# Gathering and transposing the 64-row tiles of two successive experts together, with a side buffer for the second

**Profiler page.** One profiled execution on the slowest core, in us unless ns is written; L12 is line 12 of the kernel. 1 busy time (PEld: TensorE's weight loads), 2 busy tenths in 40 slices (PEclk: granted clock), 3 DMA queues, 4 the chain that ended last, 5 costly groups with the idle time before them and its releaser, 6 DMA issues. The chain is left out here.

```text
span 1039.9 us, 17956 instructions
## 1 busy us (share of the span) xinstructions
PE 1014.6 (98%) x5630; PEld 890.8 (86%) x5634; DVE 712.1 (68%) x1406; ACT 556.0 (53%) x1030; POOL 450.2 (43%) x424
## 2 busy tenths in 40 slices
PE   7899999999999989999999999999999999999996
PEld 4688788788888879999989999888998889998985
DVE  5767457356787775777777777776777777777651
ACT  5763354442235554566655655565656655656652
POOL 2202002001032654666456665556566556665523
PEclk9999999999999998999999999999999999999999
DMA  8201200101225875787777877777788767787735
GB/s 307 105 1 41 102 1 31 52 1 71 94 82 179 219 172 135 181 181 198 181 189 188 176 184 184 184 187 182 169 181 212 168 166 206 169 178 189 197 87 68
DMA packets 84403, 150.70 MB, mean 145 GB/s; under 512 B 8288, under 2 KB 43360, under 8 KB 84352
## 3 DMA queue, kind: packets, MB, share of 16 engines
q0 software_dynamic: 26000, 61.23, 30.3%
q1 hardware_dynamic: 57776, 87.77, 26.3%
q10 hardware_dynamic: 576, 1.05, 0.3%
HBM read 113.71 MB, written 36.31 MB: 144 GB/s over the span
## 5 line engine op out<-in xcount | busy, mean ns | idle before, releaser
L591 POOL DMA_INDIRECT out<-ys,add_idx x115 | 257.1, 2236 | 208.9 <-ACT ys L938 183.3
L1584 PE MATMUL bank<-eT,e_full 128*128 128x448 f32 (+1 forms) x512 | 184.8, 361 | 4.8 <-issue 4.8
L1586 PE MATMUL bank<-eT,e_full 128*128 128x448 f32 (+1 forms) x512 | 181.9, 355 | 0.0
L1585 PE MATMUL bank<-eT,e_full 128*128 128x448 f32 (+1 forms) x512 | 181.7, 355 | 0.0
L582 POOL DMA_INDIRECT eg<-xn_rows,idx x128 | 135.2, 1056 | 67.2 <-issue 28.6
L1585 PE MATMUL bank<-e_down,ehT 128*128 128x512 f32 (+1 forms) x288 | 112.9, 392 | 0.0
L1584 PE MATMUL bank<-e_down,ehT 128*128 128x512 f32 (+1 forms) x288 | 112.5, 391 | 0.0
L1586 PE MATMUL bank<-e_down,ehT 128*128 128x512 f32 (+1 forms) x288 | 112.5, 391 | 0.0
L951 ACT ACTIVATE eh<-bank 128x448 f32<-128x448 f32 (+1 forms) x64 | 33.5, 523 | 145.2 <-PE bank L1586 145.2
L1584 PEld LDWEIGHTS bank<-eT,e_full 128*128 128x128 f32 x512 | 97.1, 190 | 10.5 <-issue 5.3
L1585 PEld LDWEIGHTS bank<-eT,e_full 128*128 128x128 f32 x512 | 97.3, 190 | 5.1
(11 more groups left out here) (228 smaller groups left out, 2273.9 us busy)
## 6 DMA issues: line engine op xcount, KB each, us to landing
raw<-in_L_ffn_w_gate SPq DMA_DIRECT2D x32, 704.0 KB, 5.7
raw<-in_L_ffn_w_up SPq DMA_DIRECT2D x32, 704.0 KB, 4.4
raw<-in_L_ffn_w_down SPq DMA_DIRECT2D x32, 512.0 KB, 4.4
raw<-in_L_ffn_w_down SPq DMA_DIRECT2D x32, 192.0 KB, 4.7
out<-x_sb SPq DMA_DIRECT2D x16, 256.0 KB, 2.0
xn_rows<-xn SPq DMA_DIRECT2D x14, 256.0 KB, 2.0
x_sb<-in_x SPq DMA_DIRECT2D x3, 1024.0 KB, 10.0
ctx_sb<-in_ctx SPq DMA_DIRECT2D x4, 512.0 KB, 4.4
```

The lines of the kernel that those rows point to most:

```text
L591: pool.indirect_dma_start(out=out_rows, in_=ys[j][0:rows, :], in_offset=None, out_offset=bass.IndirectOffsetOnAxis(ap=add_of(q, j)[0:rows, ...
L1584: pe.matmul(ps, lhs[0], rhs[0], start=start, stop=False)
L1585: pe.matmul(ps, lhs[0], rhs[1], start=False, stop=False)
L1586: return pe.matmul(ps, lhs[1], rhs[0], start=False, stop=stop)
```

**Timings so far.**

- time, median of 3 runs: 1040.39 us (1039.71 to 1043.23)
- the profiled execution's own time: 1041.64 us
- its span in the trace: 1039.9 us
- PE (matmul) busy: 1014.6 us, 98%
- PEld (weight load) busy: 890.8 us, 86%
- DVE (VectorE) busy: 712.1 us, 68%
- ACT (ScalarE) busy: 556.0 us, 53%
- POOL (GpSimd) busy: 450.2 us, 43%
- TensorE clock granted, mean: 0.994 of full

**Reference program.**

```python
x = x + tanh(g_xattn[0]) * attention(layernorm(x), ctx, Wq, bq, Wk, bk)
x2d = layernorm(x)                                   # 2048 x 512
scores = softmax(x2d @ wg_router.T)                  # 2048 x 32
topk_w, topk_idx = top_k(scores, 6); topk_w /= sum(topk_w)
# rows of expert e, in order of token, at most C = 2 * (T * 6 // 32) = 768
xe[e] = x2d[tokens of e]
g = xe @ w_gate; u = xe @ w_up                       # 512 -> 352
ye = (silu(g) * u) @ w_down                          # 352 -> 512
y[token] = sum over its 6 experts of ye * topk_w
x = x + tanh(g_ffn[0]) * (y + shared_expert(x2d))
```

**Patch.** The 64 rows of an even expert's fourth tile and the 64 rows of the next expert's are listed in one column of 128 row numbers (`halves_tab`, filled where the tables are finished). One gather fetches both, one set of four transposes turns both, and it is done where the even expert is due. ScalarE and VectorE then write the first half to `eT[0]` and the second half to a new pair of side buffers; where the odd expert is due they copy the side buffers to `eT[1]` (hi by ScalarE, lo by VectorE). The down products of an odd expert also wait for the side buffer's lo. Semaphores `halves_psum`, `side_hi`, `side_lo` and `halves_idx` are added, and `eT_psum` counts three tiles for each expert instead of four. The products, the scatter and the branches for experts of fewer rows are as before.

```diff
--- before.py
+++ after.py
@@ -200,6 +200,8 @@
                 w_tab=sa("w_tab", [P, E * NBLK]),
                 idx=[sa(f"idx{i}", [P, BLK], I32) for i in range(2)],
                 add_idx=[sa(f"add_idx{i}", [P, BLK], I32) for i in range(2)],
+                halves_at=sa("halves_at", [P, 1], I32), halves_tab=sa("halves_tab", [P, E // 2], I32),
+                side=[sa(f"side{i}", [P, KD, HALF], F32R) for i in range(2)],
             )
 
         inner_a, A = attention_memory()
...
@@ -583,6 +589,15 @@
                                         in_offset=bass.IndirectOffsetOnAxis(ap=idx_of(q, j), axis=0)
                                         ).then_inc(eg_in[j], 16)
 
+            def gather_halves(i):
+
+                pool.tensor_copy(S["halves_at"][:], S["halves_tab"][:, bass.ds(i, 1)]).then_inc(halves_idx, 1)
+                pool.wait_ge(halves_idx, i + 1)
+                pool.nop(nofuse=True)
+                pool.indirect_dma_start(out=S["eg"][FULL][:], out_offset=None, in_=xn_dram,
+                                        in_offset=bass.IndirectOffsetOnAxis(ap=S["halves_at"][:], axis=0)
+                                        ).then_inc(eg_in[FULL], 16)
+
             def scatter(e, q, j):
 
                 pool.wait_ge(y_scaled, BLK * e + j + 1)
@@ -615,9 +630,12 @@
                 ins.then_inc(idx_done, 1)
                 pool.wait_ge(idx_done, e + 3)
                 if left == 2:
-                    for j in range(BLK):
-                        pool.wait_ge(eT_psum, BLK * (e + 1) + j + 1)
+                    for j in range(FULL):
+                        pool.wait_ge(eT_psum, FULL * (e + 1) + j + 1)
                         gather(e + 2, q, j)
+                    if q == 0:
+                        pool.wait_ge(halves_psum, i + 1)
+                        gather_halves(i + 1)
 
                 def four():
                     experts_before_added(e)
@@ -638,10 +656,11 @@
             index_row(0, 0).then_inc(idx_done, 1)
             index_row(1, 1).then_inc(idx_done, 1)
             pool.wait_ge(idx_done, 1)
-            for j in range(BLK):
+            for j in range(FULL):
                 gather(0, 0, j)
+            gather_halves(0)
             pool.wait_ge(idx_done, 2)
-            for j in range(BLK):
+            for j in range(FULL):
                 pool.wait_ge(eT_psum, j + 1)
                 gather(1, 1, j)
             pool.wait_ge(most_ready, 1)
@@ -913,15 +932,27 @@
 
             def eT_hi_part(e, q, j):
 
-                act.wait_ge(eT_psum, BLK * e + j + 1)
+                act.wait_ge(eT_psum, FULL * e + j + 1)
                 if isinstance(e, int) and e == 1 and j == 0:
                     act.wait_ge(shared_stored, 16 * NT)
-                n = P if j < FULL else HALF
                 src = bank[e0_bank(e, j)][:].rearrange("p (c t) -> p c t", t=P)
-                act.activation(eT[q][0][:, :, j * P:j * P + n], src[:, :, 0:n], ACT.Copy).then_inc(eT_hi, 1)
-
-            for j in range(BLK):
+                act.activation(eT[q][0][:, :, j * P:(j + 1) * P], src, ACT.Copy).then_inc(eT_hi, 1)
+
+            def halves_hi_part(e, i):
+
+                act.wait_ge(halves_psum, i + 1)
+                src = bank[e0_bank(e, FULL)][:].rearrange("p (c t) -> p c t", t=P)
+                act.activation(eT[0][0][:, :, FULL * P:MAIN], src[:, :, 0:HALF], ACT.Copy).then_inc(eT_hi, 1)
+                act.activation(S["side"][0][:], src[:, :, HALF:P], ACT.Copy).then_inc(side_hi, 1)
+
+            def side_hi_part(i):
+
+                act.wait_ge(side_hi, i + 1)
+                act.activation(eT[1][0][:, :, FULL * P:MAIN], S["side"][0][:].bitcast(F32), ACT.Copy).then_inc(eT_hi, 1)
+
+            for j in range(FULL):
                 eT_hi_part(0, 0, j)
+            halves_hi_part(0, 0)
             act.wait_ge(down_done, NT)
             expert_weight_hi(0, 0, DOWN)
             act.wait_ge(most_ready, 1)
@@ -990,7 +1021,10 @@
                     silu(1, n)
                     if left:
                         eT_hi_part(e + 1, 1 - q, 2)
-                        eT_hi_part(e + 1, 1 - q, 3)
+                        if q:
+                            halves_hi_part(e + 1, i + 1)
+                        else:
+                            side_hi_part(i)
                     h_hi(1, n)
                     weights(UP)
                     copy_rest(n)
@@ -1325,6 +1359,9 @@
                 flat = lambda v: v[:].rearrange("p e a -> p (e a)")
                 cols = bass.ds(2 * NBLK * i, 2 * NBLK)
                 dve.tensor_scalar(S["row_tab"][:, cols], flat(S["t2"]), zero_row[:, 0:1], None, ALU.add)
+                for n in range(2):
+                    dve.tensor_scalar(S["halves_tab"][n * HALF:(n + 1) * HALF, bass.ds(i, 1)],
+                                      S["t2"][0:HALF, n, FULL:FULL + 1], zero_row[0:HALF, 0:1], None, ALU.add)
                 dve.wait_ge(tab_link, 6 * i + 6)
                 dve.tensor_tensor(S["add_tab"][:, cols].rearrange("p (e r a) -> p e r a", r=NBLK // FULL, a=FULL),
                                   thirds(S["v2"][:]), other, ALU.add)
@@ -1333,11 +1370,23 @@
 
             def eT_lo_part(e, q, j):
                 dve.wait_ge(eT_hi, BLK * e + j + 1)
-                n = P if j < FULL else HALF
                 src = bank[e0_bank(e, j)][:].rearrange("p (c t) -> p c t", t=P)
-                cols = slice(j * P, j * P + n)
-                dve.tensor_tensor(eT[q][1][:, :, cols], src[:, :, 0:n], eT[q][0][:, :, cols], ALU.subtract
+                cols = slice(j * P, (j + 1) * P)
+                dve.tensor_tensor(eT[q][1][:, :, cols], src, eT[q][0][:, :, cols], ALU.subtract).then_inc(eT_lo, 1)
+
+            def halves_lo_part(e, i):
+                dve.wait_ge(eT_hi, BLK * e + BLK)
+                dve.wait_ge(side_hi, i + 1)
+                src = bank[e0_bank(e, FULL)][:].rearrange("p (c t) -> p c t", t=P)
+                cols = slice(FULL * P, MAIN)
+                dve.tensor_tensor(eT[0][1][:, :, cols], src[:, :, 0:HALF], eT[0][0][:, :, cols], ALU.subtract
                                   ).then_inc(eT_lo, 1)
+                dve.tensor_tensor(S["side"][1][:], src[:, :, HALF:P], S["side"][0][:], ALU.subtract
+                                  ).then_inc(side_lo, 1)
+
+            def side_lo_part(e, i):
+                dve.wait_ge(side_lo, i + 1)
+                dve.tensor_copy(eT[1][1][:, :, FULL * P:MAIN], S["side"][1][:].bitcast(F32)).then_inc(eT_lo, 1)
 
             ctx_lo(0, 0)
             ctx_lo(0, 1)
@@ -1485,7 +1534,7 @@
             table_values(2, 0)
             add_shared(last, 2)
             eT_lo_part(0, 0, 2)
-            eT_lo_part(0, 0, 3)
+            halves_lo_part(0, 0)
             add_shared(last, 3)
             expert_weight_lo(0, 0, DOWN)
             table_values(3, 1)
@@ -1543,7 +1592,10 @@
                     make_eh(1, n)
                     if left:
                         eT_lo_part(e + 1, 1 - q, 2)
-                        eT_lo_part(e + 1, 1 - q, 3)
+                        if q:
+                            halves_lo_part(e + 1, i + 1)
+                        else:
+                            side_lo_part(e + 1, i)
                     h_lo(1, n)
                     if isinstance(e, int) and e == 0:
                         finish_tables(1)
@@ -1839,18 +1891,25 @@
                         pe.wait_ge(h_done, TILES)
                     if j >= 2:
                         pe.wait_ge(eT_lo, j - 1)
-                elif j < FULL:
-                    if not (isinstance(e, int) and e == 1):
-                        pe.wait_ge(y_scaled, BLK * (e - 2) + j + 1)
-                    elif j == 0:
-                        pe.wait_ge(shared_added, NT)
-                        pe.wait_ge(eT_lo, BLK)
-                else:
-                    pe.wait_ge(eT_lo, BLK * e + 1)
+                elif not (isinstance(e, int) and e == 1):
+                    pe.wait_ge(y_scaled, BLK * (e - 2) + j + 1)
+                elif j == 0:
+                    pe.wait_ge(shared_added, NT)
+                    pe.wait_ge(eT_lo, BLK)
+                    pe.wait_ge(side_lo, 1)
                 for c in range(KD):
                     ins = pe.transpose(bank[e0_bank(e, j)][:, c * P:(c + 1) * P], S["eg"][j][:, c * P:(c + 1) * P],
                                        ident[:])
                 ins.then_inc(eT_psum, 1)
+
+            def turn_halves(e, i):
+
+                pe.wait_ge(eg_in[FULL], 16 * (i + 1))
+                pe.wait_ge(eT_lo, 2 if isinstance(e, int) and e == 0 else BLK * e + 1)
+                for c in range(KD):
+                    ins = pe.transpose(bank[e0_bank(e, FULL)][:, c * P:(c + 1) * P],
+                                       S["eg"][FULL][:, c * P:(c + 1) * P], ident[:])
+                ins.then_inc(halves_psum, 1)
 
             logits(B - 1, 3)
             shared_gate_up(B - 1, 0)
@@ -1866,7 +1925,7 @@
             turn_e(0, 1)
             shared_down(B - 1, 2)
             turn_e(0, 2)
```

(11 more changed lines are left out.)

**After the run.** The kernel needs nearly the same time, 0.26% less.

The changed kernel takes 1038.56 us (median of 20 runs, 1036.31 to 1039.67) against 1041.26 us (20 runs, 1039.61 to 1043.23) for the kernel before. The ratio is 0.9974, with a 95% interval of 0.9967 to 0.9981: faster by 2.7 us, where 6.3 us were forecast, and outside the forecast range of 1031.5 to 1037.5 us. The change of 0.26% lies in the band "within 0.3%", which was given a chance of 0.14. The profiled execution took 1038.94 us, its span is 1037.3 us (before: 1041.64 and 1039.9).

What follows compares the result with a forecast made beforehand. The prediction took TensorE to set the pace in the expert loop; 16 removed turns at 0.40 us save 6.3 us, and added operations cost nothing on the path, giving 1034.1 us, range 1031.5 to 1037.5.

Steps and rivals of the forecast that it cites:

- All 16 turns are gain, 16 x 0.40 = 6.3 us: TensorE, expert loop: removing the transposes of every odd expert's fourth tile saves 0.40 us a turn, 6.3 us in all.
- 1.9 us of room ahead of both hidden tiles: Second and third hidden tiles are done 1.9 us before TensorE's down products need them, so added operations stay off the path.
- The small copies for the index column are beside the path too: Copies filling the column of row numbers were claimed not to delay TensorE; no time was given for them.
- The side operations cost at most 0.5 us on each engine and use up room: Side-half operation per two experts on ScalarE and VectorE: at most 0.5 us each, using about 1 us of room.
- The other side: Experts with 384 rows: less room, TensorE waits about 1 us in each of 16 pairs; 1050 us; slower given 0.06.

**Why the prediction missed.**

**The main cause of the measured gain was not in the forecast.** The kernel became 2.7 us faster because TensorE waits less for its own code in the first pass of the expert loop. Experts 2 and 3, which are that pass, took 7.9 us longer than experts 4 and 5 before, and 4.6 us longer after. With 8 instructions that only wait for what was long fulfilled put where the turn had been, and no work, the difference is 8.25 us and the kernel takes 1041.79 us, ratio 1.0009 (0.9999 to 1.0019) to the kernel before: all of the gain is gone, while experts 4 to 27 take the same 532.4 us.

The eight traces fall into two groups by the length of this code, 7.3 to 9.0 us and 1.8 to 4.6 us. Both groups hold kernels with the old gathers and kernels with the new ones. Of the 7.9 us some 5 are the wait (4.84 us ahead of the first product of expert 3, 2.94 after), and the rest is the clock: behind the wait TensorE ran 19 matmuls at 1.2 GHz before and 9 after.

In the two traces, which differ by 2.6 us, the first pass gives 3.3 us. The removed turns give 3.5 us in the eight even experts of 448 rows, and the eight of 384 rows lose 2.0 us. A new wait of 0.6 us behind expert 28 takes the gain of that expert's turn and 0.3 us more. The start and the end are 1.6 us longer, which no run explains; a rest of 0.2 us is spread over the other experts.

The packets of an instruction queue show what is missing. A block of 16 KiB lands at 388.7 us before, and TensorE's first product of expert 3 starts at 390.5. In the kernel with the 8 waits it is 389.3 and 391.2, and with three of the four transposes left out of the kernel before 385.5 and 387.3. The product starts 1.8 us behind the block in seven of the eight traces, and 2.3 us in the changed kernel (386.0 and 388.2). From this I take the queue to be TensorE's. In the kernels with the short code this block is requested before the last product of expert 2 starts, and in those with the long code 1.9 to 3.5 us behind it. That this is the jump over the branch not taken, from one block of code into a later one, is argued from these times and was not tried.

The Trainium skill, in "Runtime: NRT & Kernel Launch", section "Instruction fetch mechanics", says that code comes in blocks of 16 KiB, fetched in sequence, and that a jump out of the blocks at hand makes the engine wait for one. The traces agree in the size of the blocks (29 packets of this queue have 0.48 MB) and in the wait. From 430 to 960 us, inside the loop, only one block is loaded.

**"All 16 turns are gain, 16 x 0.40 = 6.3 us": the step that failed.** The prediction counted each removed turn as time won, because TensorE was busy all the time in the stretch that it had read. The price of a turn was right, and even low: an even expert of 448 rows went from 23.54 to 23.10 us, 0.44 us a turn. But half of the 16 turns stand in even experts of 384 rows, and there TensorE could not use them. Those went from 20.28 to 20.53 us. With three of the four transposes left out of the kernel before and nothing else changed, such an expert gave 0.08 us of 0.31. With the turn put back into the changed kernel such an expert stayed at 20.54 us: the removed turn is worth nothing there. In experts 4 to 27 this makes 4 x 0.44 won and 8 x 0.25 lost, zero.

**"1.9 us of room ahead of both hidden tiles": read from one expert, and the wrong one.** The prediction measured how long hidden tiles are done before the down products take them, and found room enough for the added operations. That expert was number 17, odd and of 448 rows. The turn is saved in even experts, whose VectorE has the table work in addition, and with 384 rows the third hidden tile is needed after 18 down matmuls and not 22. In such an expert the third hidden tile was done 0.24 to 0.28 us before TensorE took it. Even less of this could be used: 0.08 us when only three transposes were left out, and 0.16 us when only the two column operations were added (0.42 us of work, 0.26 us lost). The trace of before had this, three experts further on.

**"The small copies for the index column are beside the path too": wrong.** They take 0.42 us on VectorE, at the end of the table work, ahead of the product that ScalarE waits 1.05 us for. Added alone to the kernel before, they made each even expert of 384 rows 0.26 us longer and the kernel 1.0025 (1.0013 to 1.0036) of its time. Put later in VectorE's queue, they gave 0.35 us back in these experts and took 0.37 us from the next ones, 44.08 us a pair against 44.06. VectorE is 68% busy on average, but with the operations put there it works 7.9 us without a break from the third hidden tile of such an expert up to `vals`, for which TensorE then waits.

**"The side operations cost at most 0.5 us on each engine and use up room": right in size, and harmless.** In an odd expert of 448 rows VectorE's took 0.41 us and left 1.6 us of room. The copies out of the side buffer were cut to 2 columns in a kernel with the column operations put later, and an even expert of 384 rows took 20.17 us against 20.18, so there they are not on the chain.

**The other side was named with the right place and the wrong amount.** The rival said that in experts with 384 rows the room is smaller and the added operations make TensorE wait about 1 us in 16 pairs. TensorE waited 0.69 us in 8 pairs, of which 0.44 us were what the turn had saved. This belonged into the sum and not beside it.

**What to carry to other kernels.**

When work is taken off the engine that sets the pace, find the room behind it in every kind of pass (even and odd, each branch, each size), in the trace, at the point where the work is removed; the smallest decides, and beside an engine at 68% there can be next to none. Price tiny operations at what the trace shows (here 0.21 us for one element a partition) and ask what waits behind them. And when the code of an engine changes length in a loop with branches, compare the first pass of the loop: put instructions without work in place of what was removed, before the removal is given the credit.

**What the runs showed of the hardware.**

- TensorE's wait in the first pass of the loop depends on a few instructions: 8 more in each branch moved it from 2.94 to 5.92 us without a releaser, and the whole kernel from 1038.56 to 1041.79 us.
- With the wait of 4.84 us the granted clock stood at 0.50 for 6.83 us, so the wait is paid a second time: 19 matmuls at steps of 0.32 in place of 0.175 us are 2.8 us. With a wait of 1.55 us it did not fall.
- Among traces with the same TensorE code the first pass still differs, 1.8 to 4.6 us above the second. The length of the wait (1.55 to 2.94 us) and the clock (not lowered, or at 0.50 for 3.41 us) make up this difference. What sets the length of the wait there is open; it is as large as the whole gain.
- The 20 runs of the changed kernel spread over 3.4 us, and at its ends the spread goes with the clock: six runs with a mean granted clock of 0.994 took 1038.95 to 1039.67 us, and the one with 0.997 took 1036.31 us. Experts 4 to 27 in the traces of that kernel and of the one with the 8 waits agree within 0.05 us.
